# One list of 107 tiles in place of two of 71 and 47 for the first mixture-of-experts FFN, with another order of GpSimd's scatters and gathers

### What is the reference?

```python
x = x + 0.5 * ffn(layernorm(x))     # 12 experts, each token goes to its best 3
x = x + mixer(layernorm(x))         # gates, a recurrence along the sequence, a small gated MLP
x = x + 0.5 * ffn(layernorm(x))     # the same weights again

def ffn(x):                         # per token: 3 of 12 experts, weighted by a softmax of 3 logits
    topw, sel = top_k(x @ Wg, 3)
    cw = scatter(softmax(topw), sel)
    h = gelu(x @ Wup[e] + bup[e])               # 128 -> 512, for each expert e
    return sum_e cw[:, e] * (h @ Wdown[e] + bdown[e])   # 512 -> 128
```

### What was edited?

The first FFN becomes one list of 107 tiles, worked off as 60 + 47. Sequences 0 to 3 and parts of 4 to 7 fill the first 60: from tile 36 on, the index is worked out over all 32 token tiles (a third one-hot table, steps Q2 to Q11, KC, TQ, IC). Each expert has its part-filled tile once for the whole FFN. Rows of sequences 4 to 7 that don't fit are scattered, 48 scatters in place of 36. The results of tiles 36 to 59 are stored twice, for both groups of sequences. The mixers of sequences 0 to 3 run in tiles of the second part, those of 4 to 7 in the second FFN. In GpSimd's order the scatters of sequence 3 (K 3) move ahead of the gathers of 4 to 7.

```diff
-SEQS = ((0, 1, 2, 3, 4), (5, 6, 7), (0, 1, 2), (3, 4, 5, 6, 7))
+SEQS = ((0, 1, 2, 3), (4, 5, 6, 7), (0, 1, 2), (3, 4, 5, 6, 7))
-NTL = tuple((K * n * P + E * (P - 1)) // P for n in NT)
+FULL = K * NT[0] + E
+NTL = (FULL, K * NTT + E - 1 - FULL) + tuple((K * n * P + E * (P - 1)) // P for n in NT[2:])
+GM = -((E * (P - 1) - K * NT[0] * P) // P) // 4
+NM = 4 * GM
...
+THIRD = [("V", "ST", 4, 4), ("V", "ST", 5, 5), ("V", "ST", 6, 6), ("V", "ST", 7, 7), ("V", "RT", 0, 8),
+         ("PA", "T", 4, 5), ("PA", "T", 5, 6), ("PA", "T", 6, 7), ("PA", "T", 7, 8),
+         ("PV", "L", 4, 6), ("PV", "L", 5, 7), ("PV", "L", 6, 8), ("PV", "L", 7, 9),
+         ("A", "N", 4, 9), ("A", "N", 5, 10), ("A", "N", 6, 11), ("A", "N", 7, 12),
+         ("V", "Q2", 0, 9), ("P", "KC", 0, 10), ("V", "Q3", 0, 11), ("V", "Q4", 0, 12), ("V", "Q5", 0, 13), ("V", "Q6", 0, 14),
+         ("V", "Q7", 0, 15)]
+THIRD += [("V", "Q8", s, 16 + s // 2) for s in range(NS)] + [("A", "TQ", s, 17 + s) for s in range(NS)]
+THIRD += [("V", "R8", s, 15 + s) for s in SEQS[1]]
+THIRD += [("P", "IC", 0, 25), ("V", "Q10", 0, 26), ("V", "Q11", 0, 27), ("V", "Q12", 1, 28), ("A", "Z", 1, 29), ("V", "Z1", 1, 29),
+          ("V", "Z2", 1, 30), ("V", "Z3", 1, 31), ("V", "Y3", 1, 33)]
...
-SCATTERED = tuple(min(K * NT[1], max(0, (3 * (k - 14)) // 4)) for k in range(NTL[0] - AHEAD))
+SCATTERED = tuple(min(K * NT[1], max(0, 3 * (k - 14) // 5) if k < NM - AHEAD - 1 else k + 1) for k in range(NTL[0] - AHEAD))
...
-CHAIN_AT = (7, 13, 18, 23, 29, 53, 59, 65)
-POOL = (("Y", 0), ("Y", 1), ("Y", 2), ("Y", 3), ("Y", 4), ("K", 0), ("K", 1), ("K", 2), ("Y", 5), ("Y", 6), ("Y", 7),
-        ("K", 3), ("K", 4), ("K", 5), ("K", 6), ("K", 7))
+CHAIN_AT = (7, 13, 19, 25, 53, 59, 65, 72)
+POOL = (("Y", 0), ("Y", 1), ("Y", 2), ("Y", 3), ("K", 0), ("K", 1), ("K", 2), ("K", 3), ("Y", 4), ("Y", 5), ("Y", 6),
+        ("Y", 7), ("K", 4), ("K", 5), ("K", 6), ("K", 7))
...
+                if k == NM:
+                    e.wait_ge(s_xnc, 48)
+                    e.wait_ge(s_sg, 3)
...
+            def tile_hot(q, a, b):
+                e.tensor_tensor(
+                    TE[q][:, :, :, 0:b - a].rearrange("p t k i -> p (t k) i"),
...
+                    a, b, tiles, before = {"IA": (0, NA[0], NF, 0), "IB": (NA[0], NM, NT[0], NF),
+                                           "IC": (NM, NTL[0], NTT, NF + NT[0])}[kind]
```

More of the change, by code:

```diff
@@ L40 @@
 HS = 3
-FRONT = (HS, 2, 2, 3)
-GA = tuple(-((E * (P - 1) - K * 4 * f * P) // P) // 4 for f in FRONT)
+FRONT = (HS, 4, 2, 3)
+GA = tuple(-((E * (P - 1) - K * 4 * f * P) // P) // 4 * (n != 1) for n, f in enumerate(FRONT))
 NA = tuple(4 * g for g in GA)
+GM = -((E * (P - 1) - K * NT[0] * P) // P) // 4
+NM = 4 * GM
 NF, NB = 4 * HS, NT[0] - 4 * HS
@@ L53 @@
 NROW = 7
-NR = 5
-ZERO = 4 * P
+NR = 4
+ZERO = NTT * P // 2
 BEYOND = 16384.0
@@ L131, in schedule @@
         put(engines, -1, kind, s, 0)
-    for engines, kind, s, at in SECOND:
+    for engines, kind, s, at in SECOND + THIRD:
         put(engines, at, kind, s, 0)
@@ L141, in schedule @@
             put(engines, TILE0[1] + at + after, kind, s, 1)
+    for x in range(E // 2):
+        put("S", 30 + x, "P", 1, x)
     for n, (a, b) in TABLES_AT.items():
@@ L339, in macaron_kernel @@
         st6, mv = sb("st6", [P, NTT, 6]), sb("mv", [P, NTT, 2])
         v1, nr, na, nb = (sb(n, [P, NTT]) for n in ("v1", "nr", "na", "nb"))
[L341 to L344, removed]
@@ new lines, in macaron_kernel @@
+        MF1, run1, MG1 = (sb(n, [P, E, NF], BF16) for n in ("MF1", "run1", "MG1"))
+        MF2, run2, MG2 = (sb(n, [P, E, NB], BF16) for n in ("MF2", "run2", "MG2"))
+        MF3, run3, MG3 = (sb(n, [P, E, NT[1]], BF16) for n in ("MF3", "run3", "MG3"))
+        CT, c3, c4 = sb("CT", [P, NTT, E]), sb("c3", [P, E]), sb("c4", [P, E])
+        RR0 = sb("RR0", [P, E])
+        MK, SL = sb("MK", [P, NTT, E]), sb("SL", [P, NTT, E])
+        M16a = MK[:, :, :].bitcast(BF16)[:, :, 0:E]
+        lim, lim1, lim2, lim3, limw, step1, step2, step3, mixed = (sb(n, [P, E]) for n in (
+            "lim", "lim1", "lim2", "lim3", "limw", "step1", "step2", "step3", "mixed"))
@@ L350, in macaron_kernel @@
+        wB, remB, endB, basB, don1, don2, donC, remC, endC, basC, endR, basR = (sb(n, [P, EX]) for n in (
+            "wB", "remB", "endB", "basB", "don1", "don2", "donC", "remC", "endC", "basC", "endR", "basR"))
+        tk16, PS = sb("tk16", [P, NTT, K, E]), sb("PS", [P, NTT, K])
+        MK2 = tk16[:, 0:NT[0], 0, :]
+        PI, PM = sb("PI", [P, NTT, K], I32), sb("PM", [P, NTT, K], I32)
+        PF, TF = sb("PF", [P, NTT, K]), sb("TF", [P, NTT, K])
         SG = sb("SG", [P, NTL[0]], U32)
@@ L398, in macaron_kernel @@
         YL = [WY[:, 4 * q:4 * q + 4] for q in range(4)] + [YG[:, 12:16]]
-        hot = YG[:, :, :, :].rearrange("p t k d -> p (t k d)").bitcast(F16)
-        PO = hot[:, 0:NT[0] * K * P].rearrange("p (t k r) -> p t k r", k=K, r=P)
-        TE = hot[:, NT[0] * K * P:NT[0] * K * (P + NTL[0])].rearrange("p (t k i) -> p t k i", k=K, i=NTL[0])
+        PO = YG[:, :, :, :].rearrange("p t k d -> p (t k d)").bitcast(F16).rearrange("p (t k r) -> p t k r", k=K, r=P)
+        TE = [b[:, :].bitcast(F16)[:, 0:4 * K * NA[0]].rearrange("p (t k i) -> p t k i", k=K, i=NA[0])
+              for b in tg[0:4] + ag[0:4]]
         s_x = [sem(f"s_x{i}") for i in range(NS)]
@@ L538, in _ @@
             e.wait_ge(s_cst, 1)
-            e.dma_start(xna[ZERO:ZERO + 1, :], pad[0:1, 0:D]).then_inc(s_xn0, 16)
-            e.dma_start(xn0[ZERO:ZERO + 1, :], pad[0:1, 0:D]).then_inc(s_xn3, 16)
+            for to, signal in ((xna, s_xna), (xnb, s_xnb), (xnc, s_xnc)):
+                e.dma_start(to[ZERO:ZERO + 1, :], pad[0:1, 0:D]).then_inc(signal, 16)
+            e.dma_start(xna[NF * P:ZERO, :].rearrange("(t p) d -> p t d", p=P),
+                        pad[:, 0:D].rearrange("p (o d) -> p o d", o=1).to_broadcast([P, ZERO // P - NF, D])).then_inc(s_xna, 16)
             for n in range(1, NPH):
@@ L605, in store_y @@
                 e.wait_ge(s_Y, TILE0[n] + 4 * g + size(n, g))
-                e.dma_start(ys[n].rearrange("(j p) d -> p j d", p=P)[:, 4 * g:4 * g + size(n, g), :],
-                            Ys[m % NYS][:, 0:size(n, g), :]).then_inc(s_ys[m % NYS], 16)
+                for to, at in homes(n, g):
+                    e.dma_start(ys[to].rearrange("(j p) d -> p j d", p=P)[:, 4 * at:4 * at + size(n, g), :],
+                                Ys[m % NYS][:, 0:size(n, g), :]).then_inc(s_ys[m % NYS], 16)
             def store(g, a=0, b=4):
@@ L620, in _ @@
             for i, (n, k) in enumerate(TILES):
[L621 to L624, removed]
+                if i == 4:
+                    e.wait_ge(s_xn, 4)
+                    spread_rows(xnb, 0, 4, s_xnb)
+                    spread_rows(xnc, 0, 4, s_xnc)
+                if i == 14:
+                    e.wait_ge(s_xn, NS)
+                    spread_rows(xnc, 4, 8, s_xnc)
                 for step in SLOTS["S"][i]:
@@ L714, in _ @@
             e.tensor_scalar(eF[:], ei0[:], float(D), None, ALU.mult).then_inc(s_tf, 1)
-            a_top, x_top, row_top, k_top = (e.to_reg(n) for n in (NF * P, NT[0] * P, E * CAP - 1, K * NT[3] * P - 1))
-            y_top = {n: e.to_reg(n * P - 1) for n in sorted(set(NTL[:3]))}
+            a_top, x_top, row_top, k_top = (e.to_reg(n) for n in (ZERO, T, E * CAP - 1, K * NT[3] * P - 1))
+            y_top = [e.to_reg(n - 1) for n in YROWS]
             def gather_x(k):
@@ L873, in side @@
                         for k in range(K):
-                            i = e.matmul(inv[:, a:b], PO[:, t, k, :], TE[:, t, k, a:b], start=(t == 0 and k == 0),
-                                         stop=(t == tiles - 1 and k == K - 1))
+                            i = e.matmul(inv[:, 0:b - a], PO[:, t, k, :], TE[t // 4][:, t % 4, k, 0:b - a],
+                                         start=(t == 0 and k == 0), stop=(t == tiles - 1 and k == K - 1))
                     i.then_inc(s_inv, 1)
@@ L1029, in side @@
                     e.wait_ge(s_l1, c)
-                    for w in scattered(1, s - 4) if s in SEQS[1] else [(s_xn0, 16 * (HS + 1)), (s_xn3, 48)]:
+                    for w in [(s_xna, 16 * (HS + 2)), (s_xnb, 32), (s_xnc, 48)] + (scattered(1, s - 3) if s in SEQS[1] else []):
                         e.wait_ge(*w)
@@ L1044, in side @@
                     i.then_inc(s_xn, 1)
-                elif kind in ("TO", "TP"):
-                    a, b = (0, NA[0]) if kind == "TO" else (NA[0], NTL[0])
-                    e.wait_ge(s_ot, s + 1 if kind == "TO" else HS + s + 1)
-                    for t in range(4 * s, 4 * s + 4):
-                        e.activation(TE[:, t, :, a:b], TE[:, t, :, a:b], ACT.Copy, scale=tok[:, t:t + 1]).then_inc(s_to, 1)
+                elif kind in ("TO", "TP", "TQ"):
+                    a, b, before = {"TO": (0, NA[0], 0), "TP": (NA[0], NM, HS), "TQ": (NM, NTL[0], HS + 4)}[kind]
+                    e.wait_ge(s_ot, before + s + 1)
```

(170 more changed lines are left out.)

218 lines of the change are left out of this document (97 added, 121 removed), and 3 rows, old and new, of the table SECOND.

### What did one profiled run look like?

The page is one execution under the profiler, slowest core; times in us unless marked ns, Lnnn a source line. Parts: engine busy times, 40 slices in busy tenths (PEclk is TensorE's granted clock), DMA queues, the critical chain, the costliest instruction groups (busy, mean ns, idle before and its releaser), DMA issues.

```text
span 951.4 us, 18015 instructions
## 1 busy us (share of the span) xinstructions
PE 655.9 (69%) x4635; PEld 596.8 (63%) x4635; DVE 353.4 (37%) x1683; ACT 422.0 (44%) x1308; POOL 414.7 (44%) x432
## 2 busy tenths in 40 slices
PE   6579757687972147976776311699677668888884
PEld 6478647677971046865666211688567658878882
DVE  8554412420100024876565103367535212121223
ACT  4376323543640034864455001378345335545454
POOL 1542565555047741022532774400542466566660
PEclk9989868878995577997887655799887779999998
DMA  8765434455572133532245212354334646656626
GB/s 245 202 170 149 123 92 127 142 166 142 166 209 74 50 105 111 144 106 86 64 125 145 74 50 85 111 157 142 95 107 130 171 130 185 184 149 181 187 67 232
DMA packets 120888, 128.04 MB, mean 135 GB/s; under 512 B 16990, under 2 KB 83475, under 8 KB 120790
## 3 DMA queue, kind: packets, MB, share of 16 engines
q1 hardware_dynamic: 105494, 99.73, 36.5%
q0 software_dynamic: 12992, 26.04, 9.7%
q10 hardware_dynamic: 2304, 1.11, 0.4%
HBM read 96.52 MB, written 31.02 MB: 134 GB/s over the span
## 4 chain that ended last, share of the span: by engine, by line
PE 41%; another core or an unknown queue 29%; DVE 13%; issue 11%; ACT 2%; DMA 2%; POOL 1%; DVEq 0%; ACTq 0%; POOLq 0%; SPq 0%
PE ps L973 16%; PE ps L960 15%; PE ps L930 2%; PE ps L818 2%; DVE Ys L1755 2%; ACT hT L1130 1%; PE ps L844 1%; PE ps L1006 1%; PE ps L901 1%; DVE st L1192 1%; PE ps L902 1%; POOL yk L772 1%; DVE X L1248 1%; DMA yk<-Ys,row 1%
## 5 line engine op out<-in xcount | busy, mean ns | idle before, releaser
L1130 ACT ACTIVATE hT<-ps,BU 128x128 f32<-128x128 f32 x944 | 266.9, 376 | 376.6 <-remote 258.6
L960 PE MATMUL ps<-xT,WU 128*128 128x128 f32 x1888 | 285.2, 297 | 95.4 <-issue 60.2
L973 PE MATMUL ps<-WD,hT 128*128 x1888 | 283.2, 294 | 79.7 <-issue 57.8
L960 PEld LDWEIGHTS ps<-xT,WU 128*128 128x128 f32 x1888 | 259.2, 211 | 113.8 <-issue 113.4
L973 PEld LDWEIGHTS ps<-WD,hT 128*128 128x128 f32 x1888 | 255.9, 208 | 87.8 <-issue 87.2
L1755 DVE TENSOR_TENSOR Ys<-ps,BD 128x128 f32<-128x128 f32 x236 | 67.3, 289 | 525.0 <-remote 324.8
L744 POOL DMA_INDIRECT xs<-XN,SX x132 | 133.5, 1012 | 249.0 <-issue 197.3
L761 POOL DMA_INDIRECT YG<-ys,SY x132 | 133.4, 1011 | 106.0 <-DMA ys<-Ys 55.4
L772 POOL DMA_INDIRECT yk<-Ys,row x71 | 70.5, 993 | 66.8 <-DVE Ys L1755 54.3
L731 POOL DMA_INDIRECT xl<-xn,SG x47 | 48.1, 1024 | 49.3 <-PE ps L930 27.8
L1103 ACT ACTIVATE xT<-ps 128x512 f32<-128x512 f32 (+1 forms) x55 | 32.9, 599 | 50.8 <-remote 40.5
(11 more groups left out here) (280 smaller groups left out, 568.7 us busy)
## 6 DMA issues: line engine op xcount, KB each, us to landing
WU<-in_L_ffn_Wup_dram SPq DMA_DIRECT2D x236, 256.0 KB
ys<-Ys SPq DMA_DIRECT2D x39, 256.0 KB
xl<-xs SPq DMA_DIRECT2D x94, 64.0 KB, 2.1
xl<-xs SPq DMA_DIRECT2D x71, 66.0 KB, 2.0
WD<-in_L_ffn_Wdown_dram SPq DMA_DIRECT2D x12, 256.0 KB, 4.8
WD<-yk SPq DMA_DIRECT2D x4, 768.0 KB, 6.6
xs<-XN,SX POOLq DMA_INDIRECT x132
YG<-ys,SY POOLq DMA_INDIRECT x132
```

Source lines behind the costliest of these rows:

```text
L960: x = e.matmul(HB[i % 2][:, c * P:(c + 1) * P], WU[i % NW][:, c * P:(c + 1) * P], xT[m % 2][:, j * P:(j + 1) * P], start=True, stop=True)
L973: x = e.matmul(YB[i % 2][:, 0:D], hT[i % 3][:, c * P:(c + 1) * P], WDf[:, bass.ds(r + c * P, P)], start=(c == 0), stop=(c == C - 1))
L1130: x = e.activation(hT[i % 3][:, c * P:(c + 1) * P], HB[i % 2][:, c * P:(c + 1) * P], ACT.Gelu, bias=BU[:, bass.ds(b + c, 1)])
```

### How fast was the old version?

| | us |
|---|---|
| median of 3 | 954.16 (952.51 to 954.56) |
| profiled execution | 953.09, its span 951.4 |
| TensorE matmuls busy | 655.9 (69%) |
| VectorE busy | 353.4 (37%) |
| ScalarE busy | 422.0 (44%) |
| GpSimd busy | 414.7 (44%) |

### What was expected?

TensorE's 1.79 us per tile and standstills during GpSimd's back-to-back indirect transfers were taken as bounds. 954 - 20 + 6 + 2 = 942 us, less 5 us for dearer removed tiles: 937 us, 920 to 954 in 8 of 10 cases.

### Did it help?

New time over old: 1.0248, so slower.

The kernel after takes 975.18 us (median of 10, 969.11 to 977.65), the kernel before 952.09 us (median of 10, 944.61 to 954.56): a ratio of 1.0248, 95% interval 1.0215 to 1.0281. The change costs 2.5%, some 23 us. The ratios leave out the few executions in which the chip was in a slower state; the medians in us have them in.

A forecast was written before the change was run, and what follows sets the result against it.

The forecast's parts named there:

- Removing 11 tiles saves about 20 us: First FFN: 11 of 236 tiles go (71 + 47 become 60 + 47), at 1.79 us each 20 us saved, some costing more.
- The number of transfers stays, so the standstill stays: GpSimd: 11 row gathers go, 12 scatters come; at 0.8 to 1 us per indirect transfer, the standstill should stay.
- The warning in the prediction: Strongest way to slower: sequence 3's scatters plus 6 gathers, and 20 scatters in one first-list run, give 964 us; slower 0.14.
- The 2 us that the forecast charged for it: Second FFN: sequence 3's scatters, ready only two tiles in, hold up the next gathers; 2 us more.
- a shift: Standstill only shifts: sequence 4's 12 gathers leave the first long run for the second, which sequence 4's scatters leave.
- The third index was charged with 6 us: Third table's added matmuls, scalings and compares mostly fit idle time; packed into tiles 15 to 26, they cost 6 us.

### Why was the prediction wrong?

The forecast was 937 us with 920 to 954 as its range, 17 us faster; the kernel takes 975.18 us, a ratio of 1.0248 to the kernel before, some 23 us slower.

**The main cause: the change lets GpSimd issue its gathers and scatters of the first list in two runs of 25 and 24 without a pause, and TensorE is idle for 19 and 21 us of the 32 us that each of them lasts.** With each of the first list's 48 scatters made to wait for a tile of TensorE's, and nothing else changed, the ratio to the kernel before falls from 1.0248 (1.0215 to 1.0281) to 1.0020 (0.9979 to 1.0060). The first list falls from 228 to 198 us, TensorE's idle time in it from 70 to 46 us. Those are traces of two chips; on the chip of the second, the same list without these waits took 226 us.

**Removing 11 tiles saves about 20 us: right, but hidden.** At 1.79 us for an undisturbed tile that was the sum, and the first list with its scatters paced is 198 us long, 18 us shorter than the 216 us of 71 tiles before. This figure already has in it what the added routing steps cost and what faster tiles give, so it agrees with the sum of the terms rather than with the first alone.

**The number of transfers stays, so the standstill stays: this step failed.** The prediction priced each indirect transfer at 0.8 to 1 us of standstill "whatever waits for it". The number did stay (406 and 407, 518 us in runs in both kernels), but TensorE's idle time within the runs went from 195 to 232 us. What sets it is the grouping. The price was read from two stretches of one long run each, (40 - 8.78)/32 = 0.98 and (40 - 14.15)/31 = 0.83 us; the mixed stretch beside them, where runs of 7 had pauses between them, gives only (40 - 30.32)/22 = 0.44 us, which the reading passed over. In the first list a transfer cost TensorE 33/91 = 0.36 us before and 55/92 = 0.60 us after. The first half of the reading was right: nobody has to wait for the data. Sixteen added gathers whose rows no other engine needs cost 12 us in the first list when they came in one run (281.0 us at its end in place of 269.5) and nothing there in pairs (269.2). Seven of the old code's 13 runs in that list, with three scatters to every four gathers, had a length of 7 transfers, some 9 us. The new `SCATTERED` lets 20 scatters go at one step, and after a wait of 22 us for the third index 12 gathers and 12 scatters were due at once.

**The warning in the prediction was half right.** It saw 20 scatters in one run, and the 12 scatters of sequence 3 with the gathers behind them, as the way to 964 us. Its terms don't add up to that: 18 and 20 transfers at 1.25 us are 47.5 us, and its 984 has 30 us over the 954. The first was the loss, together with the run of 24 that it didn't see. The second shows no cost: with the gathers put back ahead of those scatters the ratio was 1.0250 (1.0210 to 1.0289), and either order gives a single run of 60. The 2 us that the forecast charged for it lie within that spread.

**Where the mixers stand was charged with nothing.** Sequence 4's mixer and its 12 gathers go from the second list to the third, and the last scatters run into the fourth. The prediction called this a shift: the gathers leave the first long run and join the second, from which sequence 4's scatters leave. The traces show neither. Before, these gathers were a run of 12 by themselves (TensorE idle for 6 us), and sequence 4's scatters are one in both kernels; so the second long run grows from 48 to 60 transfers and TensorE's idle time in it from 48 to 61 us. On the two old lists this shift alone, with the order and the places that go with it, gave a ratio of 1.0100 (1.0043 to 1.0158), and lists two to four grew by 12 us in its trace, as they grew by 14 us in the kernel after. TensorE's idle time within runs there went from 154 to 167 us with the shift alone and to 168 us in the kernel after, which would fit the main cause. But with those mixers started three or four tiles earlier it was 153 us, and no gain in time shows (1.0244, 1.0161 to 1.0327): time leaves the fourth list and comes back in the third. So why the shift costs 1% stays open.

**The third index was charged with 6 us.** The steps themselves are as cheap as in the kernel before (248 ns a compare against 254). Tiles 4 to 14 take 51 us in place of 28, with waits of 6.17 and 3.52 us of TensorE for VectorE among them; part of that is work which before stood at tiles 14 to 28. No run took this apart from the tiles saved.

Together: the change costs 2.5%, pacing gives back 2.3% and the shift alone costs 1.0%. Pacing leaves the later lists as they are; what it brings out is the first list's saving, which about makes up for their loss. With those runs broken up and without the shift, the estimate from these three ratios is 0.8% faster than before, some 8 us; from the paced first list alone it is 18 us. No run has both, so the forecast's 17 us is neither confirmed nor refuted for that case.

### What carries over to other kernels?

Don't price GpSimd's indirect transfers one by one: look at how long they run without a pause, and at what TensorE does some 6 to 10 us into such a run. Where a queue of them can pile up behind one late input, tie them to the consumer's progress, as one wait per scatter did here for 2.3% of the time. Before counting what a shorter list saves, lay the two timelines of the engine that feeds it side by side, not only the counts.

### What did the runs show of the hardware?

In a long run of indirect transfers each takes about 1.0 us of GpSimd with 0.30 us between them, and TensorE, after some 6 us at its pace (10 us in the run of 16 added gathers), issues a tile's eight matmul records one by one or with waits of up to 11 us ahead of them that the profile mostly calls "issue". In pairs with pauses of over 1 us, as many transfers left its pace untouched (37.20 against 36.97 us of matmuls in the same 40 us).

The granted clock goes the same way: 0.96 of full speed in that window in pairs and 0.74 in one run. After a standstill the eight records of a tile's part take 2.05 us at first, against 1.06 us at full pace, so a run costs more than TensorE's idle time within it: in the run of 16 gathers TensorE was idle for 6.6 us, and the list ended 12 us later than with pairs.

TensorE isn't alone. In the run of 25 VectorE is idle for 19.43 us, which the profile calls "issue" too, and four loads of tile weights, which SyncE issues, are spread over 32.29 us of it and just behind it, where the next four take 4.08 us (timelines, kernel after):

```profile
143.22 0.29 DVE L1898 TENSOR_TENSOR Ys<-ps,BD 128x128 f32<-128x128 f32 x1 [19.43 <-issue]
...
114.90 32.29 SPq L593 DMA_DIRECT2D WU<-in_L_ffn_Wup_dram  x4
...
150.19 4.08 SPq L593 DMA_DIRECT2D WU<-in_L_ffn_Wup_dram  x4
```

In the kernel each such load waits until TensorE is done with an earlier tile, and VectorE waits for TensorE's sums, so these rows don't say which engine held up which.

The Trainium skill, in "SBUF — State Buffer", "Who interferes with whom", says that a DMA never contends with a compute engine and that TensorE and ScalarE never wait on anyone; the section is on the ports of SBUF, the on-chip memory. Here TensorE stood during GpSimd's transfers, with no result of theirs waited for. Whether that happens at a port, in the issue of instructions, or in the other transfers that feed the tiles, no run shows. So the two sentences aren't refuted for the ports, but they don't carry over to the pace of a whole kernel.
